# DLRM tower: ScalarE fetches one table row set for two tiles, and two products move ahead of two turns

**Profile.** How to read it: one execution, slowest core, us unless ns; L and a number is a source line. 1 busy time by engine, 2 the same in 40 slices (tenths; PEclk the granted TensorE clock), 3 DMA queues, 4 the chain that set the end, 5 groups by cost and what they waited for, 6 DMA issues and landing times.

```text
span 565.2 us, 10614 instructions
## 1 busy us (share of the span) xinstructions
PE 525.5 (93%) x2578; PEld 477.0 (84%) x2578; DVE 343.2 (61%) x1140; ACT 232.8 (41%) x718; POOL 407.6 (72%) x443
## 2 busy tenths in 40 slices
PE   0687899899999999999999999999999999999998
PEld 0477889799988989889897998989898898979985
DVE  2655748366583746648374674837567484746764
ACT  3644244261624526253451625345162534516251
POOL 6777777777777777777777777777777777777701
PEclk9789999999999999999999999999999999999999
DMA  7756222222222122222222222222212222211200
GB/s 239 234 180 173 57 54 54 57 54 53 56 55 54 52 60 53 54 57 54 55 54 57 53 54 58 53 54 55 56 52 54 58 55 52 57 52 52 54 3 3
DMA packets 22179, 38.03 MB, mean 67 GB/s; under 512 B 9572, under 2 KB 11492, under 8 KB 22116
## 3 DMA queue, kind: packets, MB, share of 16 engines
q0 software_dynamic: 13600, 27.88, 18.8%
q1 hardware_dynamic: 8516, 9.46, 5.4%
HBM read 37.30 MB, written 0.01 MB: 66 GB/s over the span
## 4 chain that ended last, share of the span: by engine, by line
PE 42%; POOL 40%; issue 13%; DMA 4%; ACT 1%; DVE 0%; ACTq 0%; POOLq 0%; DVEq 0%
POOL emb L289 40%; PE ps_acc L347 9%; PE ps_acc L348 8%; PE ps_acc L349 8%; PE ps_gram L372 5%; PE ps_acc L405 5%; PE ps_t L318 4%; DMA emb<-in_tbl,idx 3%; PE ps_gram L450 2%; PE ps_gram L443 1%; PE ps_gram L401 1%; ACT g_buf L644 0%; PE ps_t L485 0%; DMA idx_first<-in_ids 0%; PE ps_acc L458 0%
## 5 line engine op out<-in xcount | busy, mean ns | idle before, releaser
L289 POOL DMA_INDIRECT emb<-in_tbl,idx x398 | 376.5, 946 | 121.4 <-issue 116.2
L347 PE MATMUL ps_acc<-w_hi,emb_x 128*128 128x512 f32 x432 | 196.1, 454 | 2.6 <-DVE emb_x L705 1.7
L348 PE MATMUL ps_acc<-w_lo,emb_x 128*128 128x512 f32 x432 | 173.8, 402 | 0.0
L726 DVE COPY g_buf<-ps_gram 32x112 f32<-32x112 f32 x480 | 129.6, 270 | 72.7 <-PE ps_gram L372 66.3
L349 PE MATMUL ps_acc<-w_hi,emb_x 128*128 128x512 f32 x432 | 173.5, 402 | 0.0
L579 ACT ACTIVATE emb_x<-ps_t 128x512 fp32r<-128x512 f32 (+1 forms) x111 | 63.2, 584 | 245.9 <-PE ps_t L318 226.9
L705 DVE TENSOR_TENSOR emb_x<-ps_t,emb_x 128x512 fp32r<-128x512 f32 (+1 forms) x111 | 72.6, 667 | 131.2 <-ACT emb_x L579 129.6
L635 ACT ACTIVATE g_buf<-ps_gram 32x112 f32<-32x112 f32 x480 | 122.7, 256 | 58.0 <-PE ps_gram L372 53.1
L347 PEld LDWEIGHTS ps_acc<-w_hi,emb_x 128*128 128x128 f32 x432 | 131.0, 303 | 8.2 <-issue 5.7
L348 PEld LDWEIGHTS ps_acc<-w_lo,emb_x 128*128 128x128 f32 x432 | 134.3, 311 | 0.6
L349 PEld LDWEIGHTS ps_acc<-w_hi,emb_x 128*128 128x128 f32 x432 | 131.8, 305 | 0.6
(11 more groups left out here) (69 smaller groups left out, 192.1 us busy)
## 6 DMA issues: line engine op xcount, KB each, us to landing
ahead<-in_tbl SPq DMA_DIRECT2D x896, 0.5 KB
g_buf<-in_W_top SPq DMA_DIRECT2D x27, 256.0 KB, 4.3
emb<-in_tbl,idx POOLq DMA_INDIRECT x398, 2.5
w_cols<-in_W_top SPq DMA_DIRECT2D x1, 512.0 KB
w<-in_W_top SPq DMA_DIRECT2D x1, 512.0 KB
emb<-in_tbl,idx_first POOLq DMA_INDIRECT x27, 2.5
w_cols<-in_W_top SPq DMA_DIRECT2D x1, 222.0 KB
idx<-in_ids SPq DMA_DIRECT2D x1, 216.0 KB, 4.6
```

The source lines that it names most:

```text
L289: pool.indirect_dma_start(out=emb[:, f * D:(f + 1) * D], out_offset=None, in_=tables[f], in_offset=bass.IndirectOffsetOnAxis(ap=rows, axis ...
L347: pe.matmul(acc, emb_part(0, f), w_hi[:, f, :], start=(f == 0), stop=False)
L348: pe.matmul(acc, emb_part(0, f), w_lo[:, f, :], start=False, stop=False)
L726: last = dve.tensor_copy(target, source)
```

**Starting point.**

| what | value |
|---|---|
| time, median of 3 (lowest, highest) | 567.27 us (567.18, 567.28) |
| time of the profiled execution, its span | 567.01 us, 565.2 us |
| TensorE matmul busy | 525.5 us, 93% |
| TensorE weight load busy | 477.0 us, 84% |
| VectorE busy | 343.2 us, 61% |
| ScalarE busy | 232.8 us, 41% |
| GpSimd busy | 407.6 us, 72% |
| the 425 indirect DMAs of GpSimd | 404.1 us busy, 0.95 to 1.02 us each |
| row fetches issued by SyncE | 896 of 0.5 KB |

**Task.**

```python
def reference(dense_ctx, ids, tbl_0, ..., tbl_26, W_top1, b_top1, W_top2, b_top2, W_top3):
    e = jnp.stack([tbl_0[ids[:, 0]], ..., tbl_26[ids[:, 26]]], axis=1)      # 2048 x 27 x 128
    g = jnp.einsum('bfd,bgd->bfg', e, e)[:, _TRIU_I, _TRIU_J]                # 351 pairs of features
    h = jnp.concatenate([e.reshape(2048, -1), g, dense_ctx], axis=1)         # 2048 x 3823
    h = jnp.maximum(h @ W_top1 + b_top1, 0.0)                                # 512
    h = jnp.maximum(h @ W_top2 + b_top2, 0.0)                                # 256
    return h @ W_top3
```

**Patch.** For tiles 8 and 15, feature 22 (of group 5) is no longer fetched by an indirect DMA of GpSimd. ScalarE fetches its 128 rows with one DMA each, twenty rows in each of tiles 1 to 14 (eight in tiles 7 and 14): the rows of tile 8 during tiles 1 to 7, those of tile 15 during tiles 8 to 14. In each tile it first reads twenty ids into registers, and issues six rows ahead of the split of group 2, ten ahead of the split of group 4 and four ahead of the split of group 6. Taking the columns out of PSUM moves ahead of the split of group 5. On TensorE the first two products of group 3 move ahead of the turns of groups 4 and 5 in tiles 0 to 14.

```diff
@@ -56,6 +56,11 @@
     AHEAD = 23
     AHEAD_TILES = [3, 5, 7, 9, 11, 13, 15]
     NA = len(AHEAD_TILES)
+    BESIDE = 22
+    BESIDE_TILES = [8, 15]
+    NB = len(BESIDE_TILES)
+    A_TILE = 20
+    SLOTS = [(0, 6), (6, 16), (16, 20)]
     LOAD = 32
     HALF = H1 // 2
 
@@ -81,6 +86,8 @@
         emb = sb("emb", [P, NF * D])
         ahead = sb("ahead", [P, NA, D])
         idx_ahead = sb("idx_ahead", [NA, P], i32)
+        beside = sb("beside", [P, NB, D])
+        idx_beside = sb("idx_beside", [NB, P], i32)
         g_buf = sb("g_buf", [P, 2 * Q * XW])
         gram = sb("gram", [P, NF, NF])
         cols = sb("cols", [P, NCOL])
@@ -121,6 +128,8 @@
         s_gather_last = sem("s_gather_last")
         s_ids_ahead = sem("s_ids_ahead")
         s_ahead = [sem(f"s_ahead{t}") for t in AHEAD_TILES]
+        s_ids_beside = sem("s_ids_beside")
+        s_beside = [sem(f"s_beside{t}") for t in BESIDE_TILES]
         s_zero = sem("s_zero")
         s_ident = sem("s_ident")
         s_pads = sem("s_pads")
@@ -154,12 +163,14 @@
 
         def fetched_ahead(t, f):
 
-            return f == AHEAD and t in AHEAD_TILES
+            return (f == AHEAD and t in AHEAD_TILES) or (f == BESIDE and t in BESIDE_TILES)
 
         def rows_of(t, f):
 
-            if fetched_ahead(t, f):
+            if f == AHEAD and t in AHEAD_TILES:
                 return ahead[:, AHEAD_TILES.index(t), :]
+            if f == BESIDE and t in BESIDE_TILES:
+                return beside[:, BESIDE_TILES.index(t), :]
             return emb[:, f * D:(f + 1) * D]
 
         def gathered(t, g):
@@ -232,6 +243,10 @@
                     sp.dma_start(idx_ahead[n:n + 1, :], ids.rearrange(
                         "(p t) f -> t f p", t=TILES)[t, AHEAD:AHEAD + 1, :]
                         ).then_inc(s_ids_ahead, 16)
+                for n, t in enumerate(BESIDE_TILES):
+                    sp.dma_start(idx_beside[n:n + 1, :], ids.rearrange(
+                        "(p t) f -> t f p", t=TILES)[t, BESIDE:BESIDE + 1, :]
+                        ).then_inc(s_ids_beside, 16)
             sp.wait_ge(s_pe_t, NG)
             sp.dma_start(w_cols[:, 0:FULL, :], w_top1[NF * D:(NF + FULL) * D, :].rearrange(
                 "(c p) n -> p c n", p=P)).then_inc(s_w_late, 16)
@@ -312,6 +327,8 @@
                 pe.wait_ge(s_gather[g], gathered(t, g))
                 if AHEAD in GROUPS[g] and t in AHEAD_TILES:
                     pe.wait_ge(s_ahead[AHEAD_TILES.index(t)], 16 * P)
+                if BESIDE in GROUPS[g] and t in BESIDE_TILES:
+                    pe.wait_ge(s_beside[BESIDE_TILES.index(t)], 16 * P)
                 if n >= 2:
                     pe.wait_ge(s_emb_lo, n - 1)
                 for i, f in enumerate(GROUPS[g]):
@@ -502,11 +519,14 @@
                 turn_group(t, 3)
                 multiply_group(t, 1)
                 multiply_group(t, 2)
+                for f in GROUPS[3][:2]:
+                    multiply(t, f)
                 turn_group(t, 4)
                 turn_group(t, 5)
                 if t > 0:
                     turn_columns(t - 1)
-                multiply_group(t, 3)
+                for f in GROUPS[3][2:]:
+                    multiply(t, f)
                 if t > 0:
                     multiply_columns(t - 1)
                 turn_group(t, 6)
@@ -656,17 +676,43 @@
                 act.wait_ge(s_l2, t)
                 act.activation(h1_t[:, HALF:H1], ps_t[:, 0, 0:HALF], ACT.Copy).then_inc(s_h1_out, 1)
 
+            def load_ids(t):
+                n, first = (t - 1) // (TILES // 2 - 1), (t - 1) % (TILES // 2 - 1) * A_TILE
+                if t == 1:
+                    act.wait_ge(s_ids_beside, 16 * NB)
+                _, loaded = nc.values_load_multi_w_load_instructions(
+                    idx_beside[n:n + 1, first:min(first + A_TILE, P)],
+                    engines=[mybir.EngineType.Activation],
+                    min_val=0, max_val=tables[BESIDE].shape[0] - 1,
+                    skip_runtime_bounds_check_because="an id is a row of its table")
+                return n, first, loaded
+
+            def fetch_beside(picked, slot):
+                n, first, loaded = picked
+                for i in range(*SLOTS[slot]):
+                    if i < len(loaded):
+                        act.dma_start(beside[first + i:first + i + 1, n, :],
+                                      tables[BESIDE][bass.ds(loaded[i], 1), :]
+                                      ).then_inc(s_beside[n], 16)
+
             for t in range(TILES - 1):
                 for g in range(NG):
                     if t == 0:
                         for c in GROUPS[g]:
                             split_weights(c)
+                    if t > 0 and g == 2:
+                        picked = load_ids(t)
+                        fetch_beside(picked, 0)
+                    if t > 0 and g == 4:
+                        fetch_beside(picked, 1)
+                    if t > 0 and g == 6:
+                        fetch_beside(picked, 2)
+                    if t > 0 and g == 5:
+                        take_columns(t - 1)
                     if t == 0 or g > 0:
                         split_group(t, g)
                     if t > 0 and g == 3:
                         place_context(t - 1)
-                    if t > 0 and g == 5:
-                        take_columns(t - 1)
                     if t > 0 and g == 6:
                         relu_h1(t - 1)
                 for k in ACT_UNITS:
```

**Forecast.** GpSimd's gathers were taken to set the pace to tile 14; a gather less (1.25 us) and two moved products (1.4 us) sum to 2.65 us, giving 564.6 us, with 563.5 to 568.5 holding it 8 times in 10.

**After the run.** Change in run time: -0.36%.

The changed kernel takes 565.29 us (median of 6 runs, 564.83 to 565.96) against 567.27 us before (6 runs, 567.03 to 567.95): 1.98 us less. The ratio is 0.9964, 95% interval 0.9953 to 0.9975. The profiled execution took 565.61 us with a span of 563.4 us.

The account below looks back on a forecast made before the run.

Parts of the forecast that it names:

- What bounds the kernel: Tiles 2 to 14: GpSimd's gathers set the pace at 1.25 us each, held at most 0.3 us; TensorE barely faster.
- Two products out of the work behind the last landing: TensorE, tile 14: two products moved ahead of the turns leave the work behind group 5's landing, 0.71 us each, 1.4 us.
- One gather less ahead of that landing: GpSimd: dropping tile 8's gather brings the landing of group 5 in tile 14 forward by 1.25 us.
- last binding landing: Landing of group 5's gathered rows in tile 14, on the path to the end; TensorE waits 1.37 us there.
- Tile 15's dropped gather brings nothing: Tile 15: TensorE reaches the turns after the rows have landed, so dropping that gather gains nothing.
- ScalarE's cost: ScalarE: ten rows take 4.9 us in about 6.9 us idle ahead of group 4's split; register reads come on top.
- The forecast's way to the other side: ScalarE's rows at twice SyncE's pitch delay columns over a microsecond in 14 tiles, about 579 us; slower by over 0.2%: 0.16.
- the sum: Whole kernel: 1.25 us from tile 8's dropped gather plus 1.4 us from two moved products, 2.65 us faster.

**Why the prediction was right, and where a term was missing.**

The prediction was 564.6 us, 2.65 us faster, with 563.5 to 568.5 as its range. The measured 565.29 us is 1.98 us faster. The two moved products bring the larger part, 1.2 us by the spans of the kernel that has them alone and 1.4 us by the traces; the dropped gather brings 1.2 us of span and costs 0.4 us outside the gathers and the matmuls. 1.2 + 1.2 - 0.4 is the measured 2.0 us.

**What bounds the kernel: right.** The forecast said that GpSimd's gathers set the pace to tile 14 and that TensorE runs barely faster. In the trace after, the turn of group 5 in tile 14 still ends a wait of 1.09 us for gathered rows, and TensorE's turns never held GpSimd over 0.3 us.

**Two products out of the work behind the last landing, 1.4 us: right, and the main cause of the gain.** The forecast took the products out of TensorE's work behind the turn of group 5 in tile 14. From that turn to the last products of the second layer it takes 59.3 us in the old order and 57.9 us in the new one, in ten profiled executions without exception. With the products moved alone the kernel took 565.17 us against 566.41 us, ratio 0.9975 (0.9964 to 0.9985): 1.24 us by the medians, 1.4 us by the ratio.

**One gather less ahead of that landing, 1.25 us: right within the span.** The forecast let the dropped gather of tile 8 bring the last binding landing one gather pitch forward. With ScalarE's fetch and the products left in their old order, the span fell from 564.6 to 563.4 us, the time only from 566.41 to 565.65 us. Single traces can't show the 1.25 us. In the first trace of the changed kernel the last gather of group 5 in tile 14 starts only 0.31 us earlier than before, since the gathers had lost 0.9 us by the 41st one. In a second trace of the same kernel it starts 2.07 us earlier: nothing was lost at the start, and a pitch of 1.249 instead of 1.251 us over 354 gathers gave 0.75 us more.

**Tile 15's dropped gather brings nothing: right.** The forecast expected TensorE to reach that tile's turns after its rows have landed. With only tile 8's gather dropped and the products moved, 57.88 us lie between the turn in tile 14 and the last products, with tile 15's dropped too 57.88 to 57.92 us. Group 5 of tile 15 is turned without a wait in the kernel before and in the one after. Before (timeline of TensorE):

```profile
538.21 0.49 PE L318 MATMUL ps_t<-ident,emb 128*128 128x128 f32 x3
538.54 0.27 PE L318 MATMUL ps_t<-ident,ahead 128*128 128x128 f32 x1
```

After:

```profile
536.38 0.38 PE L335 MATMUL ps_t<-ident,emb 128*128 128x128 f32 x2
536.60 0.27 PE L335 MATMUL ps_t<-ident,beside 128*128 128x128 f32 x1
536.71 0.27 PE L335 MATMUL ps_t<-ident,ahead 128*128 128x128 f32 x1
```

**ScalarE's cost: nil, with more room than forecast.** The forecast took 0.49 us a row from SyncE and added the register reads on top; ScalarE's rows took 0.39 us, and 3.7 us were left idle behind the ten rows ahead of the split of group 4. The 0.49 us already held SyncE's own reads of ids: in the trace of before its rows start 0.41 us apart, and a read of 32 ids of 2.13 us stands between every 32 of them. On ScalarE the read of twenty ids took 1.42 to 1.44 us. A kernel that dropped the same gathers and fetched no rows on ScalarE had the ratio 0.9966, the change itself 0.9965 on the same chip. The forecast's way to the other side, rows at twice SyncE's pitch and about 579 us, was therefore not near. Its sum was also loose: 9.7 us in a stretch of 6.9 us with a microsecond of slack is 1.8 us late in a tile and not about one, and ten rows stand ahead of that split in twelve tiles, not in fourteen. The Trainium skill's page "DMA: Bandwidth & Descriptors", section "Issuing engines are not separate DMA queues", says that DMAs started by different engines interleave on the same 16 DMA engines, and that a second issuing engine saves only the time to start them. The runs agree: between the 41st gather and the last of group 5 in tile 14 GpSimd's pitch was 1.249 us with ScalarE's rows (442.10 us for 354 gathers, second trace of the changed kernel) and 1.249 us without them (442.16 us), and what the change saves is one gather's issue.

**What the sum lacked: 0.43 us that belong to neither the gathers nor the work behind them.** The forecast took everything else in the program as unchanged. Of the missing 0.67 us, 0.43 us lie in what is left of the measured time behind the start of the store of the result: 3.65 us before, 4.08 us after. That rest is longer in every kernel that drops the gather of feature 22 in tile 8, and in none of the others. It is not ScalarE's rows (4.08 us without them), not the moved products (3.64 us with them alone), not the three new semaphores (3.65 us) and not the two new buffers (3.73 us); it is there with tile 8's gather alone dropped and the products moved (4.00 us). The traces narrow it down to GpSimd. Against the kernel with the products alone, that last kernel has one recorded instruction less on GpSimd, 453 against 454, and as many on every other engine, 2748 in TensorE's stream of weight loads and semaphore instructions among them. The place where its extra time can be seen is also GpSimd's: the last two semaphore instructions of GpSimd, at the barrier that ends the program, start 0.383 us apart, against 0.082 to 0.085 us in the nine other traces. That is 0.30 of the 0.36 us between these two kernels. In the other kernels with the longer rest the extra time lies outside the span, where no trace shows it; that it is the same pause is argued and not shown. Why one gather less makes it stays open, and the wait that is added on TensorE for the other rows was never run without the drop. That seven gathers of feature 23 are skipped in the kernel before as well, at 3.65 us, speaks against a cost of each skipped gather. The last 0.2 us are within the scatter of the gathers: the spans differ by 2.45 us on one chip (564.6 and 562.15 us), against a forecast of 2.65 us.

**What to carry to other kernels.**

Where a stream of gathers sets the pace and the consumer has slack, the end is the last binding landing plus what the program order puts behind it. So work that doesn't need those rows belongs ahead of the wait, and it is worth its full length as long as the wait is still there (1.4 us here). A gather taken off the stream is worth one pitch if it stands ahead of the last binding wait (1.2 us of span here) and nothing if it stands behind it. Before a sum is judged by half a microsecond, split the time into start, stream, work behind it and end: here the start alone scattered by 1.2 us between executions, and the rest behind the last store moved by 0.4 us.

**What the runs showed that was not expected.**

- What is left of the time behind the start of the last store is not constant: 3.64 to 3.73 us in four traces, 4.00 to 4.08 us in six others, with the same store. In one kernel the difference lay inside the span, as a pause of GpSimd at the closing barrier, in the others outside, so neither the span nor the time over it shows it by itself.
- In the load phase single gathers take up to 1.47 us instead of 0.95 us; the 0.95 to 1.02 us in the table of before are means. All gathers longer than 1.0 us are among the first 30. The start of the 41st gather ranges from 54.51 to 55.75 us over the ten profiled executions, and from 54.80 to 55.75 us in two executions of one kernel.
- The gather pitch itself differs between executions: 444.10 us for 355 gathers before (1.251 us) and 443.25 us for as many in the kernel with two unused buffers (1.249 us). Over 355 gathers that is 0.85 us, more than half of what the products bring. On one chip, in kernels run beside each other, both values occurred (1.2513 us with both gathers dropped and nothing declared, 1.2486 us with the two buffers).
- TensorE can lose time early and owe nothing for it. From 40 to 70 us it was granted a mean clock of 0.83 after and 1.00 before, between its levels of 1.2 and 2.4 GHz; this followed a wait for rows of 2.75 us, against one of 1.38 us before. It did its column products in tile 2 at 109.43 instead of 107.60 us. In tile 14 it was waiting for rows again. The rows are the timeline of TensorE after, and then before:

```profile
41.06 0.55 PE L335 MATMUL ps_t<-ident,emb 128*128 128x128 f32 x3 [2.75 <-DMA emb<-in_tbl,idx_first]
...
42.58 0.63 PE L365 MATMUL ps_acc<-w_lo,emb_x 128*128 128x512 f32 x1
43.01 0.63 PE L366 MATMUL ps_acc<-w_hi,emb_x 128*128 128x512 f32 x1
```

```profile
41.21 0.55 PE L318 MATMUL ps_t<-ident,emb 128*128 128x128 f32 x3 [1.38 <-DMA emb<-in_tbl,idx_first]
...
42.40 0.40 PE L347 MATMUL ps_acc<-w_hi,emb_x 128*128 128x512 f32 x1
42.64 0.40 PE L348 MATMUL ps_acc<-w_lo,emb_x 128*128 128x512 f32 x1
```

The starts stand 0.43 us apart after and 0.24 us before: the same matmul at the two levels of the clock.

The Trainium skill's page "Perfetto Trace Analysis", section "DMA Instruction — SWDGE (GPSIMD)", says that a gather's recorded end is when its descriptors are written and not when its data has moved. The traces agree: the gather at 498.66 us is recorded as 0.95 us long, and the turn that waits for its rows starts at 501.12 us, 2.46 us after its start.
